# Copying pair products by whole tiles, and a single vector as the last group, in a DLRM tower

## The diff under test

For tiles 0 to 2 the copies of the pair products take all 128 samples of a tile, 32 to each copy and block of 32 partitions, in place of two parts with 16 each; the matmuls are still issued in two parts, but only the second one signals. Tile 3 uses matmuls of one sample and 32 columns as the other tiles do, in parts of 12 and 20 samples to each of the four blocks, that is 48 and 80, and its dense part of layer 1 stands behind both parts. The group of slots 4, 5 and 6 is cut into one of 4 and 5 and one of 6 alone, so that every tile has one group more. The filler matmuls at the end are 7 in place of 9. ScalarE copies the next tile's first group ahead of the pair products, and VectorE writes layer 2's output ahead of them.

```diff
-    ON_SCALAR = [[range(3), range(2)]] + [[range(2), range(2)]] * (NT - 1)
-    BUSY = 9
+    PARTS = [[(0, GPT)]] * (NT - 1) + [[(0, 12), (12, GPT)]]
+    PARTS_BY = [sum(len(of_tile) for of_tile in PARTS[:t]) for t in range(NT + 1)]
+    BUSY = 7
...
-    SLOTS = [[21, 22, 23, DENSE], [17, 18, 19, 20], [12, 13, 15, 16], [8, 9, 10], [4, 5, 6], [0, 1, 2]]
+    SLOTS = [[21, 22, 23, DENSE], [17, 18, 19, 20], [12, 13, 15, 16], [8, 9, 10], [4, 5], [6], [0, 1, 2]]
-    LONE_GROUP = [5, 3, 3, 3]
+    LONE_GROUP = [6, 3, 3, 3]
-    AFTER = [[0], [1], [2], [3], [4, 5], []]
+    AFTER = [[0], [1], [2], [3, 4], [5, 6], []]
...
+        in_two = [grams_all[:, i:i + 2].rearrange("p b g x -> p (b g) x") for i in (0, 2)]
+        IN_BANKS = [[in_two[0]], [in_two[1]], [in_two[0]], [gram[2], in_two[0]]]
...
+        def block_of(t, part, s, rows):
+            first, end = PARTS[t][part]
+            return IN_BANKS[t][part][QUAD * s:QUAD * s + rows, 0:end - first, 0:F]
+
+        def samples(t, part, s):
+            first, end = PARTS[t][part]
+            at = t * P + s * GPT
+            return slice(at + first, at + end)
...
 (ScalarE's and VectorE's pairs_out)
-                act.wait_ge(gram_done, t * NG + g + 1)
-                for s in ON_SCALAR[t][g]:
+                act.wait_ge(gram_done, PARTS_BY[t] + g + 1)
+                for s in range(0, 2):
...
 (ScalarE, tile 0)
-            pairs_out(0, 0)
             slots_out(1, 0)
             hot_out(6)
-            pairs_out(0, 1)
+            split_high(8)
+            pairs_out(0, 0)
             slots_out(1, 1)
-            split_high(8)
             hot_out(7)
...
 (ScalarE, tile 1; tile 2 likewise)
-            pairs_out(1, 0)
             slots_out(2, 0)
-            pairs_out(1, 1)
+            pairs_out(1, 0)
             slots_out(2, 1)
...
             slots_out(2, 4)
+            slots_out(2, 5)
...
 (VectorE)
-            pairs_out(0, 0)
             dve.wait_ge(wd_in, 32)
             nc.vector.tensor_tensor(w1_sum[:], w1_dense[:, 0], w1_dense[:, 1], ALU.add).then_inc(wsum_set, 1)
-            pairs_out(0, 1)
+            pairs_out(0, 0)
             one_hots(8)
...
+            h2_out(0)
             pairs_out(1, 0)
-            h2_out(0)
-            pairs_out(1, 1)
...
 (TensorE's grams)
-                if t == NT - 1:
-                    for i in range(GPB):
-                        for half in range(2):
-                            b = samples(t, g, 2 * half).start + 2 * i
-                            two = slice(b, b + 2)
-                            last = nc.tensor.matmul(two_banks[g][P // 2 * half:P // 2 * (half + 1), i, 0:2 * F],
-                                                    vecT[:, two, :].rearrange("p b s -> p (b s)"),
-                                                    vecT[:, two, 0:F], start=True, stop=True)
-                    last.then_inc(gram_done, 1)
-                    return
+                for i in range(first, end):
+                    for s in range(SPG):
+                        b = samples(t, part, s).start - PARTS[t][part][0] + i
+                        last = nc.tensor.matmul(IN_BANKS[t][part][QUAD * s:QUAD * (s + 1), i - PARTS[t][part][0], 0:F],
+                                                vecT[:, b, :], vecT[:, b, 0:F], start=True, stop=True)
+                if end == PARTS[t][part][1]:
+                    last.then_inc(gram_done, 1)
...
 (TensorE's stream)
             transposes(1, 4)
+            transposes(1, 5)
             layer1_pairs(0, 1)
...
             transposes(2, 4)
+            transposes(2, 5)
             layer1_pairs(1, 1)
...
             transposes(3, 4)
             layer3(2)
+            transposes(3, 5)
 
             grams(3, 0)
+            grams(3, 1)
             layer1_dense(3)
-            grams(3, 1)
             busy(BUSY, tp[0][:, 0])
```

More of the change, by code:

```diff
@@ L58, in dlrm_tower @@
     BANKS = 4
-    BANK_OF = [[0, 1], [2, 3], [0, 1]]
     NR = QUAD - NV
@@ L89, in dlrm_tower @@
     PAUSE = 1
-    ON_SCALAR = [[range(3), range(2)]] + [[range(2), range(2)]] * (NT - 1)
-    ON_SCALAR_BY = [len(s) for of_tile in ON_SCALAR for s in of_tile]
-    BUSY = 9
+    PARTS = [[(0, GPT)]] * (NT - 1) + [[(0, 12), (12, GPT)]]
+    PARTS_BY = [sum(len(of_tile) for of_tile in PARTS[:t]) for t in range(NT + 1)]
+    BUSY = 7
     ONES_BY = [sum(HCS[:k]) for k in range(NH + 1)]
@@ L192, in dlrm_tower @@
         gram = [grams_all[:, i] for i in range(BANKS)]
-        two_banks = [grams_all[:, 2 * g:2 * g + 2].rearrange("p b g x -> p (b g x)")
-                     .rearrange("p (g x) -> p g x", x=2 * PITCH) for g in range(NG)]
+        in_two = [grams_all[:, i:i + 2].rearrange("p b g x -> p (b g) x") for i in (0, 2)]
+        IN_BANKS = [[in_two[0]], [in_two[1]], [in_two[0]], [gram[2], in_two[0]]]
         mlp = [ps(f"mlp{i}", [P, 4, P]) for i in range(2)]
@@ L356, in free_bank @@
         def free_bank(t, g):
-            return gram[BANK_OF[t][g]].rearrange("p g x -> p (g x)")
+            return gram[2 * (t % 2) + g].rearrange("p g x -> p (g x)")
         def h2_psum(t, n):
@@ L369, in lone_psum, with copy_extra, copy_columns @@
             return tp[(GROUPS_BY[t] + LONE_GROUP[t]) % 2][0:1, 3]
-        def block_of(t, g, s, rows):
-            if t == NT - 1:
[L374 to L383, removed]
-            chunks = NC if j == 0 else NX - NC
[L386 to L392, removed]
+        def block_of(t, part, s, rows):
[5 more added lines that the diff above has]
+            return slice(at + first, at + end)
+        def copy_extra(copy, t, part, s, j):
+            chunks = NC if j == 0 else NX - NC
+            return copy(pairs[QUAD * j:QUAD * (j + 1), 0:chunks, samples(t, part, s)],
+                        block_of(t, part, s, QUAD)[:, :, NK + NC * j:NK + NC * j + chunks].rearrange("p g c -> p c g"))
+        def copy_columns(copy, t, part, s, j):
+            return copy(pairs[QUAD * j:QUAD * j + NV, :, samples(t, part, s)],
+                        block_of(t, part, s, NV)[:, :, j:NK:SPG].rearrange("p g c -> p c g"))
         @block.scalar
@@ L446, in pairs_out @@
                     if j == 1:
-                        act.wait_ge(extra_act, 2 * sum(ON_SCALAR_BY[:t * NG + g + 1]))
-                    for s in ON_SCALAR[t][g]:
+                        act.wait_ge(extra_act, 4 * (PARTS_BY[t] + g + 1))
+                    for s in range(0, 2):
                         last = copy_columns(nc.scalar.copy, t, g, s, j)
@@ L496, in _ @@
             slots_out(1, 4)
+            slots_out(1, 5)
+            slots_out(2, 0)
             pairs_out(1, 0)
-            slots_out(2, 0)
-            pairs_out(1, 1)
             slots_out(2, 1)
@@ L505, in _ @@
             slots_out(2, 4)
+            slots_out(2, 5)
+            slots_out(3, 0)
             pairs_out(2, 0)
-            slots_out(3, 0)
-            pairs_out(2, 1)
             slots_out(3, 1)
@@ L514, in _ @@
             slots_out(3, 4)
-            for g in range(NG):
-                pairs_out(3, g)
+            slots_out(3, 5)
+            pairs_out(3, 0)
+            pairs_out(3, 1)
             h1_out(3)
@@ L571, in pairs_out @@
             def pairs_out(t, g):
-                dve.wait_ge(gram_done, t * NG + g + 1)
-                for s in range(len(ON_SCALAR[t][g]), SPG):
+                dve.wait_ge(gram_done, PARTS_BY[t] + g + 1)
+                for s in range(2, SPG):
                     for j in range(2):
@@ L577, in pairs_out @@
                     if j == 1:
-                        dve.wait_ge(extra_dve, 2 * sum(SPG - n for n in ON_SCALAR_BY[:t * NG + g + 1]))
-                    for s in range(len(ON_SCALAR[t][g]), SPG):
+                        dve.wait_ge(extra_dve, 4 * (PARTS_BY[t] + g + 1))
+                    for s in range(2, SPG):
                         last = copy_columns(nc.vector.tensor_copy, t, g, s, j)
@@ L626, in _ @@
             h1_out(1)
+            h2_out(1)
             pairs_out(2, 0)
-            h2_out(1)
-            pairs_out(2, 1)
             y_out_of(1)
@@ L690, in grams @@
             def grams(t, g):
-                k = t * NG + g
                 pe.wait_ge(vec_set, GROUPS_BY[t + 1])
@@ L694, in grams @@
                 if t >= 2:
-                    copied = NG * t if t == NT - 1 else NG * (t - 2) + g + 1
+                    copied = PARTS_BY[t] if t == NT - 1 else PARTS_BY[t - 1]
                     pe.wait_ge(pairs_act, copied)
@@ L699, in grams @@
                     pe.wait_ge(y_set, t - 1)
-                if t == NT - 1:
-                    for i in range(GPB):
-                        for half in range(2):
-                            b = samples(t, g, 2 * half).start + 2 * i
-                            two = slice(b, b + 2)
-                            last = nc.tensor.matmul(two_banks[g][P // 2 * half:P // 2 * (half + 1), i, 0:2 * F],
-                                                    vecT[:, two, :].rearrange("p b s -> p (b s)"),
```

(15 more changed lines are left out.)

## The program it belongs to

```python
e = stack([tbl_f[ids[:, f]] for f in range(26)], axis=1)      # 512 x 26 x 128
sd = einsum('bfd,bd->bf', e, dense)
ss = einsum('bfd,bgd->bfg', e, e)
z = concatenate([dense, sd, ss[:, iu, ju]], axis=1)           # iu < ju
h = maximum(concatenate([z, dense], axis=1) @ W_top1 + b_top1, 0)   # 607 -> 512
h = maximum(h @ W_top2 + b_top2, 0)                                 # 512 -> 256
y = h @ W_top3                                                      # 256 -> 1
```

## The kernel as it stood

| what | value |
|---|---|
| time, median of 3 runs | 118.72 us (118.66 to 120.17) |
| profiled execution, its own time | 118.85 us |
| its span in the trace | 116.6 us |
| TensorE matmul busy | 103.4 us (89%) |
| TensorE weight load busy | 85.5 us (73%) |
| VectorE busy | 75.6 us (65%) |
| ScalarE busy | 73.4 us (63%) |
| GpSimd busy | 72.4 us (62%) |
| granted TensorE clock | full in all 40 slices |

### Profiler output for the unedited kernel

How to read it: one execution, slowest core, us unless ns; L and a number is a source line. 1 busy time by engine, 2 the same in 40 slices (tenths; PEclk the granted TensorE clock), 3 DMA queues, 4 the chain that set the end, 5 groups by cost and what they waited for, 6 DMA issues and landing times.

```text
span 116.6 us, 3542 instructions
## 1 busy us (share of the span) xinstructions
PE 103.4 (89%) x1436; PEld 85.5 (73%) x1436; DVE 75.6 (65%) x203; ACT 73.4 (63%) x182; POOL 72.4 (62%) x80
## 2 busy tenths in 40 slices
PE   4498999999988969599999999699996998996992
PEld 4154768778666659399978898589885986996990
DVE  3399999999999999999970176801489112487011
ACT  5983079998855735999937079953499614386111
POOL 3777777777777777867777777777777760000000
PEclk9999999999999999999999999999999999999999
DMA  2999989693476999322202212112222110000000
GB/s 67 287 250 235 240 200 243 149 236 83 109 210 158 216 227 237 79 51 60 56 24 63 55 45 68 51 49 63 55 55 65 48 45 23 6 8 0 0 0 1
DMA packets 6078, 12.00 MB, mean 103 GB/s; under 512 B 2525, under 2 KB 3041, under 8 KB 6046
## 3 DMA queue, kind: packets, MB, share of 16 engines
q1 hardware_dynamic: 3772, 7.10, 24.8%
q0 software_dynamic: 2272, 4.66, 16.4%
q10 hardware_dynamic: 18, 0.02, 0.1%
HBM read 11.62 MB, written 0.00 MB: 100 GB/s over the span
## 4 chain that ended last, share of the span: by engine, by line
DVE 44%; PE 34%; issue 12%; ACT 3%; POOL 2%; DMA 2%; ACTq 1%; DVEq 0%
DVE one_hot L545 30%; PE mlp L743 14%; DVE pairs L391 5%; PE gram L713 5%; DVE hot_part L554 4%; PE gram L705 3%; PE tp L654 3%; DVE pairs L386 2%; POOL emb L336 2%; DMA emb<-in_tbl,ids_sb 2%; ACT w_pair L471 2%; PE gram L685 2%; PE mlp L758 2%; PE tp L758 2%; PE gram L758 2%
## 5 line engine op out<-in xcount | busy, mean ns | idle before, releaser
L336 POOL DMA_INDIRECT emb<-in_tbl,ids_sb x71 | 71.4, 1006 | 22.5 <-issue 21.0
L685 PE MATMUL gram<-one_hot,hot_part 125*128 125x512 f32 (+1 forms) x152 | 38.8, 408 | 0.8 <-DVE hot_part L554 0.8
L545 DVE TENSOR_SCALAR one_hot<-hot_rel 125x512 fp32r<-125x512 f16 (+1 forms) x76 | 34.3, 451 | 4.1 <-ACT hot_rel L403 1.8
L685 PEld LDWEIGHTS gram<-one_hot,hot_part 125*128 125x128 f32 x152 | 28.9, 200 | 8.4 <-DVE hot_part L554 1.9
L431 ACT COPY vecT<-tp 128x384 f32<-128x384 f32 (+3 forms) x29 | 20.3, 787 | 1.5 <-PE tp L654 1.3
L743 PE MATMUL mlp<-pairs,w_pair 128*128 128x128 f32 x160 | 19.1, 276 | 1.9 <-DVE pairs L391 1.9
L743 PEld LDWEIGHTS mlp<-pairs,w_pair 128*128 128x128 f32 x160 | 18.3, 192 | 2.3 <-issue 2.2
L415 ACT CAST hot_part<-hot_tab 125x1024 fp32r<-125x1024 f32 (+2 forms) x9 | 9.4, 1049 | 11.7 <-PE gram L685 7.9
L391 ACT COPY pairs<-gram 27x80 f32<-27x80 f32 x68 | 14.7, 216 | 0.9
L391 DVE COPY pairs<-gram 27x80 f32<-27x80 f32 x60 | 14.5, 241 | 0.9
L713 PE MATMUL gram<-vecT 128*32 128x26 f32 x768 | 11.1, 194 | 3.0 <-issue 1.3
(11 more groups left out here) (49 smaller groups left out, 67.4 us busy)
## 6 DMA issues: line engine op xcount, KB each, us to landing
hot_tab<-in_tbl SPq DMA_DIRECT2D x7, 448.0 KB
emb<-in_tbl,ids_sb POOLq DMA_INDIRECT x71, 3.1
hot_tab<-in_tbl SPq DMA_DIRECT2D x2, 560.0 KB
w_dense<-in_W_top SPq DMA_DIRECT2D x2, 256.0 KB
w<-in_W_top SPq DMA_DIRECT2D x1, 512.0 KB
hot_tab<-in_tbl SPq DMA_DIRECT2D x7, 52.0 KB
dense<-in_r_dense_features SPq DMA_DIRECT2D x1, 256.0 KB, 7.9
hot_tab<-in_tbl SPq DMA_DIRECT2D x2, 65.0 KB
```

The costliest lines, as they stand in the source:

```text
L336: nc.gpsimd.indirect_dma_start(emb[:, t % 2, COLD.index(f), :], None, tables[f], bass.IndirectOffsetOnAxis(ids_sb[:, t, f:f + 1], 0)).then ...
L545: nc.vector.tensor_scalar(one_hot_of(k, c), hot_rel[:, k % RELS, 0:wide(k)], float(c), None, ALU.is_equal).then_inc(one_hot_set, 1)
L685: last = nc.tensor.matmul(hot_psum(k), hot_part[:, k % 2, part, c, :], one_hot_of(k, c), start=(part, c) == steps[0], stop=(part, c) == st ...
```

## On the chip

Change in run time: +4.5%.

The changed kernel took 125.7 us in the median of four executions (124.07 to 126.27) against 119.0 us before (118.66 to 120.17). The ratio is 1.0454 (95% interval 1.0303 to 1.0606), or 5.4 us: 124.6 us against 119.2, the means of the executions that it takes. The forecast was 122.1 us with a range up to 123.5 us: the direction was right, the size too small.

A forecast was written before the change was run, and what follows sets the result against it. TensorE's ordered stream, waiting for copies out of PSUM, was taken to bound the kernel from about 60 us. 0.3 + 0.9 + 1.8 + 0.3 + 0.7 - 0.6 = 3.4 us slower gave 122.1 us, range 120.5 to 123.5.

The forecast's parts named there:

- 4.0 us more for copies ahead of tile 3: Ahead of tile 3: later, longer pair copies and the new single groups cost 0.3 + 0.9 + 1.8 + 0.3 + 0.7 us.
- 0.6 us less in tile 3: Tail: 256 instructions in 4.0 us replace 5.1 us; larger copies leave a gain of 0.6 us.
- 0.9 forecast: Tile 1: whole-tile copies take 3.8 us where the last half tile took 3.0, costing 0.9 us more.
- 0.8 to 0.9 us each was forecast: Tiles 1 and 2: the single group waits for ScalarE to free its transpose buffer, 0.8 to 0.9 us later.
- 1.8 + 0.7 had been forecast for it: Single group: about 1.8 us in tiles 1 and 2 together, 0.7 us for exposed transpose and copy ahead of tile 3.
- 1.2, 1.8 and 1.0 had been forecast: Losses up to the products of tiles 1, 2 and 3 in turn, from terms 0.3, 0.9, 1.8, 0.3 and 0.7 us.
- the wait for gathers that was to take up the longer copies: Tile 2: longer copies push again, partly absorbed by an existing wait for gathers, net 0.3 us.
- the strongest way to the other side: Single-group waits hidden by ScalarE's fewer copies, tail gives its full 1.1 us: 119.5 us; chance of within 2% 0.24.

## Looking back

### Why the prediction was right in direction and too small

The kernel got slower by 5.4 us (ratio 1.0454, interval 1.0303 to 1.0606), where 3.4 us had been forecast. The sum had two halves: 4.0 us more for copies ahead of tile 3, right as a total though not in each of its parts, and 0.6 us less in tile 3, which had the wrong sign. The main cause of what the forecast missed is that TensorE stands still in tile 3's products because its own instructions do not arrive in time (0.36 and 2.18 us in the changed kernel).

**Main cause, first half: TensorE waits longer for copies ahead of tile 3. Right in total, about 4 us.** With tile 3 put back as it was and everything else changed, the kernel took 1.0379 times as long as before (1.0291 to 1.0467), and tile 3's products started at 102.98 us in place of 98.91: 4.1 us. The forecast for this stretch was 4.0 us. Its main steps:

- A copy of 160 elements was put at 0.32 us by the slope between copies of 16 (174 ns) and 80 elements (242 ns); it took 324 ns. So ten long and two short copies take as long as thought, and TensorE waited 1.74 us for them in tile 1 where it had waited 0.89 us: 0.85 us more, 0.9 forecast. With the copies in halves again the waits in tiles 1 and 2 fell from 1.74 and 1.44 to 0.57 and 0.58 us.
- The new group of one vector needs the transpose buffer of the group two before it. TensorE waited 0.69 us and 0.67 us for ScalarE, and transposed 0.2 us more, in each of two tiles; 0.8 to 0.9 us each was forecast. With the group merged again tile 3's products started at 100.36 us, 2.6 us ahead of the kernel that keeps the group and has tile 3 put back; 1.8 + 0.7 had been forecast for it.
- The copy of the single vector ahead of tile 3, with nothing beside it, showed as a wait of 0.46 us, on top of a transpose.

That 4.1 us so nearly met 4.0 is in part luck. In the kernel with tile 3 put back, the products of tiles 1, 2 and 3 start at 65.84, 82.79 and 102.98 us, against 65.28, 80.69 and 98.91 before: 0.6, 1.5 and 2.0 us lost in turn, where 1.2, 1.8 and 1.0 had been forecast. In the last stretch the wait for gathers that was to take up the longer copies (1.00 us before) gave way to a wait of 1.68 us for the copies, and TensorE already stood still twice inside tile 2's products, for 0.29 and 0.55 us, with nothing that it waited for.

**Main cause, second half: tile 3's products starve for instructions. Missed; this step had the wrong sign.** The forecast took tile 3's 256 matmuls at about 15 ns each, 4.0 us in one run (256 at 15 ns are 3.8) in place of 5.1 us, and from that a tail 0.6 us shorter. In the changed kernel the run took 5.55 us (105.27 to 110.82), of which 0.36 and 2.18 us were standing still, and the tail, from the first product to layer 1's pair part, was 9.6 us against 8.3. Between the stops the pace was even better than forecast, about 12 ns for each matmul (5.55 less 2.54, through 256). What failed is to take a rate measured over 128 matmuls with slower work behind them and stretch it over 256. The rest of the step was sound: the copies of the first 48 samples ended 3.8 us after the first product (109.09 us) and those of the other 80 took 3.2 us (110.90 to 114.09), so by an estimate from these rows the copies would have ended 7.0 us after the first product without the stops, and the tail would have been shorter than the 8.3 us before.

How it is shown: the kernel before with this part of the change alone took 1.0270 times as long (1.0213 to 1.0327), with 1.86 and 2.45 us of standing still after 120 and after 248 matmuls. In the second of these stops no engine of the core did anything for 2.4 us and no DMA ran, so neither copies nor PSUM nor gathers can be what it waits for. Putting 120 instructions more into the program near its start, 98 us earlier, left one stop, of 1.74 us, after 188 matmuls: 60 before the 248, and 60 matmuls with their loads are what was put in. A wait that belonged to the work in tile 3 would have stayed where it was. Where two stops fall into tile 3's products they are 256 instructions apart, and a 16 KB transfer on an instruction queue comes 2.3 to 3.0 us before TensorE goes on, in each of the eight stops of five kernels. In the changed kernel two such transfers are 3.4 us apart, and the 256 instructions between the stops were used up in 1.28 us: the rest, 2.18 us, is the stop. With matmuls of two samples, 256 instructions last 3.94 us, and the same order of work then ran without a stop and in the same time as before (1.0007, 0.9964 to 1.0050). That tile 3 doubled its instructions in this place is therefore the cause in the tail, and the order of the dense part is not. That the stops are waits for instructions is concluded from their places, from the transfers and from the idle core; the trace has no record of when an instruction arrives.

The number of transfers agrees with the spacing of the stops. On the queue that carries the 16 KB transfers a whole execution has 11 of them with 1436 matmuls and as many weight loads (the kernel before), 12 with 1560 (the changed kernel) and 13 with 1620 (the padded one). By an estimate from these counts that is one for each 249 to 261 of TensorE's matmuls and loads, and where two stops fall into tile 3 they are 256 apart. Nowhere in the eight traces are two of these transfers closer together than 3.4 us (104.76 and 108.19 us in the changed kernel). The stops are up to 2.62 us long (padded kernel, tile 0).

**The clock, not priced at all.** Near some of the long stops and waits the granted clock fell to half (0.50 in the windows). With tile 3's part alone it stood at 0.50 from 103.8 to 110.6 us, and the 14 filler matmuls took 2.90 us there where they take 1.73 us at full clock. The fillers then lay on the path themselves: in the profiled execution of the changed kernel VectorE's copies ended at 114.1 us and the fillers at 115.1 us, and layer 1's pair part began at 114.9 us, so some 0.8 us of its tail of 9.6 us are theirs. In the same execution two more such stretches, one after a stop of 1.96 us and one after the wait of 1.74 us for copies, put off tile 3's products from 102.98 to 105.27 us. After a stop of 1.95 us and the same wait of 1.74 us in the kernel with tile 3 put back the clock did not fall at all, so the same sequence can come out either way. One such fall cost nothing: with only the order of tile 3's work changed, 20 matmuls of tile 0 took 5.07 us in place of 3.72, and tile 3's products still started at 98.86 us. The rule by which the clock falls was not isolated. Nor did it always fall during the stop: in the changed kernel 20 matmuls took 5.32 us after the stop of 1.96 us, against 3.72 us, but the clock was still full when TensorE went on at 48.70 us and fell at 50.2 us.

**Why the strongest way to the other side did not come.** The forecast named one: the waits at the single groups hidden and the tail 1.1 us shorter, 119.5 us (with these two changes its own sum gives 119.8). The waits were there, 0.69 and 0.67 us, because ScalarE's copy of the earlier group, not its load of pair copies, sets them.

The sum with the measured terms: 4.1 us ahead of tile 3 and 0.9 to 1.3 us in the tail (9.2 us with the copies in halves and 9.6 us without, against 8.3) make 5.0 to 5.4 us; 5.4 were measured. The parts do not add up as single changes: 4.5 us (all but tile 3) and 3.2 us (tile 3 alone) make 7.7. What differs is the first stop, 0.36 us in the changed kernel and 1.86 us with tile 3's part alone: in the changed kernel the transfer that belongs to it came 0.5 us before the first product (104.76 and 105.27 us), in the other 0.3 us after it (99.26 and 98.93 us). That the transpose and wait of the single vector ahead of the products give this lead was not tested by itself, but with the group merged again the transfer came 0.75 us after the first product and the first stop was 1.76 us.

### What to carry to other kernels

Idle time of TensorE laid to "issue" in the middle of a run of short matmuls is a price tag, even if it stands in the profile only once, as here with 1.3 us: count the instructions between such stops, 256 in this case, and when a change doubles the instructions in a stretch, ask how long that many last. Here 3.94 us was enough and 1.3 to 1.4 us was not. Shifting the program did not cure the stretch of 512 instructions: the one shift that was tried left a stop in it, gave 4.0 us there and lost 3.7 us ahead of it. And the smaller last group was not cheaper here, since it had to wait for the buffer of the group two before it (0.69 and 0.67 us): look up when that one is freed, and add its copy to the path if nothing runs beside it.

### What the runs showed of the hardware that was not expected

- Between two stops TensorE took in 128 weight loads and 128 matmuls of 26 columns (4 column tiles in turn) in 1.28 us, about 10 ns for each pair.
- A transfer of 16 KB on the instruction queue preceded TensorE's going on by 2.3 to 2.5 us in six of eight stops (104.76 to 107.10 and 108.19 to 110.56 us in the changed kernel, 104.01 to 106.41 us in the padded one), and by 3.0 and 2.6 us with tile 3's part alone (99.26 to 102.30 and 103.39 to 106.03 us), with at most one smaller transfer of instructions in between. Why it takes that long was not tested.
- Half clock set in 0.2 us into a stop in which TensorE did nothing for 2.45 us (0.50 from 103.8 us), and lasted until 110.6 us, through over 4 us of unbroken matmuls behind it. In the changed kernel it set in 1.1 us after TensorE had gone on from a stop of 2.18 us (110.56 and 111.7 us).
